# GpSimd's weight instructions cut into pieces of 128 columns, in a three-stage transformer block on eight cores

## The chip, the cores and the metric

The kernel runs on one Trainium2 chip, on 8 cores at once. Each core has a matrix engine (TensorE, PE in the profile), a vector engine (VectorE, DVE), a scalar engine (ScalarE, ACT), a general one (GpSimd, POOL) and SyncE (SP), which starts the transfers from memory here. The engines run side by side, each through its own queue in order, and wait for each other on semaphores. The on-chip memories are SBUF, which all engines reach, and PSUM, into which TensorE writes its products.

The metric is the time of one execution in microseconds, of the slowest core; the median of several runs counts.

## What is computed

The reference is one block of three parts, each with a residual and a layer norm behind it:

```python
x = _layernorm(x + _L0_attn_ref(x, cond, Wq, bq, Wkv, bkv, Wp, bp), axis=-1)
x = _layernorm(x + _L0_xattn_ref(x, ctx_2048, ln_w, ..., wproj, ...), axis=-1)
x = _layernorm(x + _L0_ffn_ref(x, ln1_w, ..., W_in_base, W_up_base, W_down), axis=-1)
```

The first part is attention with 16 heads of 32, with queries, keys, values and probabilities quantised to 8 bits. The second normalises x, quantises it to FP8, projects it with FP8 weights that have a scale each (`wq`, `wk`, `wv` for a self-attention, `wqx` and an unquantised `w_kv_x` for a cross-attention; 16 query heads in 8 groups of 128), normalises queries and keys head by head, and projects both results with `wproj`:

```python
xq = _div_clamp_fp8(x, in_scale)
return jnp.einsum('bsi,oi->bso', xq * in_scale, wq) * w_scale
```

The third is a causal attention of 16 heads whose result modulates the gate of a feed-forward network of width 2048; gate, up and down projection are plain products. All of it is float32 outside the quantised places.

## The kernel before

Each core holds 256 tokens as two tiles of 128 rows and 512 columns, and all 8 cores run the same program with three stages: `first_attention` (tiles named `s_...`), `second_attention` (`at_...`) and `feed_forward` (`ff_...`). TensorE multiplies in the type fp32r, which rounds its operands. To keep float32 precision, a weight is used as two addends: its rounded **high part** and the **low part**, which is weight minus high part. Every product is then taken with both.

`WeightStream` carries the weights of all stages. They come in slots of 128 rows and 1024 columns, through a ring `raw` (`sh_raw`) of 8 slots. A slot has two halves: half 0, 512 columns, goes to `q` (`sh_w_q`, for queries), half 1 to `kv` (`sh_w_kv`, for keys and values). `q[0]` and `kv[0]` are the high parts, `q[1]` and `kv[1]` the low ones; both are double buffers by unit, and a unit is four slots. Units 0 to 3 are the self-attention's, 4 to 7 the cross-attention's, then come `wproj`, the third stage's query and key weights, gate and up, and down. High parts are written by ScalarE (`split_high`, L274) or VectorE (`split_high_vector`, L227). Low parts are written by `split_low`, which is called with an engine: with a scale that is still to be applied it is one `scalar_tensor_tensor` (L304), without one it is one `tensor_tensor` subtraction (L305). All 48 that GpSimd does are subtractions of 128x512: 44 on `sh_w_kv`, 4 on `sh_w_q`; VectorE does the others.

Unit 1 (slots 4 to 7) is treated ahead of time, while the first attention still runs: `scale_early` multiplies the slot in place (L282 for the 512 columns of queries, L286 for keys and for values, 256 each), `high_early` rounds it (L291), `low_early` subtracts (L295). This is the early block of GpSimd. The semaphores `early_scaled`, `early_high`, `early_ready` and `raw_scaled` count the slots.

Nothing plans the order: each engine's queue is the order in which its loop is written. GpSimd's, as far as the change goes:

- First attention (L493 to L511): the early block for slots 4 to 7, the fold of a small matrix (`sh_a_w`, L482, L484; it reads `s_a_f`, which VectorE writes on L963), then in turn the low part of slot 4's half 1, `inverse_deviations(0)`, slot 5's, `inverse_deviations(1)`, slots 6 and 7. `inverse_deviations` computes `s_rstd` (L489) from variances of VectorE, and VectorE's `sh_xn` (L927), the input of the second attention, needs it.
- Second attention: steps n = 1 to 10. In each step stand four deviations, for queries (L1464 and L1468, `at_q_rs`) and for keys (L1475 and L1478, `at_k_rs`), and between them the low parts (`weights_low`) of four slots. VectorE makes the moments that they read and normalises queries and keys with them; TensorE goes on with the result. VectorE also scales the probabilities there: `at_e` (L1620), four of 128x256 for a tile and group.
- Feed-forward (L1866 to L1872): four split products `ff_att` (L1857), with two subtractions of the down projection's weights behind each of the last two, and four more behind them. VectorE takes half 0 of the same slots (L305, `sh_w_q`), and TensorE takes both halves in turn (L2041).

Of the kernel before, what the change touches and what calls it, by code (L numbers as in the profile page):

```python
# [10 lines left out]
ALU = mybir.AluOpType  # L11
# [3 lines left out]
P = 128  # L15
D = 512
KB = D // P
# [42 lines left out]
def f32(ap):  # L60
    return ap.bitcast(F32)
# [65 lines left out]
QCOLS, KCOLS = GP * HPG * HD2, GP * HD2  # L127
# [13 lines left out]
LOADED = GU_UNIT * KB - 1 + RAWS  # L141


class WeightStream:


# [130 lines left out]
    def scale_early(self, pool, s):  # L277

        nc, i, k = self.nc, s - KB, s % KB
        pool.wait_ge(self.raw_in[s], 16)  # L280
        raw = self.raw[:, s, :]
        nc.gpsimd.tensor_scalar(raw[:, 0:QCOLS], raw[:, 0:QCOLS], self.scale[:, 0, 0, k:k + 1], 1.0, ALU.mult, ALU.mult  # L282
                                ).then_inc(self.early_scaled, 1)
        for kind in range(2):
            cut = raw[:, QCOLS + kind * KCOLS:QCOLS + (kind + 1) * KCOLS]
            last = nc.gpsimd.tensor_scalar(cut, cut, self.scale[:, 0, 1 + kind, k:k + 1], 1.0, ALU.mult, ALU.mult)  # L286
        last.then_inc(self.raw_scaled[1], 1)

    def high_early(self, pool, s):
        pool.wait_ge(self.early_scaled, s - KB + 1)  # L290
        self.nc.gpsimd.tensor_copy(self.q[0][:, 1, s % KB, :], self.raw[:, s, 0:QCOLS]).then_inc(self.early_high, 1)  # L291

    def low_early(self, pool, s):
        pool.wait_ge(self.early_high, s - KB + 1)
        self.nc.gpsimd.tensor_tensor(self.q[1][:, 1, s % KB, :], self.raw[:, s, 0:QCOLS], f32(self.q[0][:, 1, s % KB, :]),  # L295
                                     ALU.subtract).then_inc(self.early_ready, 1)

    def split_low(self, eng, ops, s, half):
        eng.wait_ge((self.q_hi_ready, self.kv_hi_ready)[half], s + 1 if half else self.q_count(s))
        if self.prescaled(s, half):  # L300
            eng.wait_ge(self.raw_scaled[half], PRESCALED[half].index(s) + 1)
        for src, hi, lo, scale in self.parts(s, half):
            scale = None if self.prescaled(s, half) else scale
            last = (ops.scalar_tensor_tensor(lo, src, scale, f32(hi), ALU.mult, ALU.subtract)  # L304
                    if scale is not None else ops.tensor_tensor(lo, src, f32(hi), ALU.subtract))  # L305
        last.then_inc((self.kv_split(s) if half else self.q_split(s))[0], 1)
# [2118 lines left out]
```

## Time and profile before

| | us |
| --- | --- |
| median of 3 runs (424.77 to 426.08) | 425.08 |
| the profiled execution | 425.07 |
| its span on core 3, the slowest | 423.3 |
| spans of the eight cores | 419.0 to 423.3 |
| TensorE busy | 372.8 (88%) |
| VectorE busy | 328.4 (78%) |
| ScalarE busy | 260.2 (61%) |
| GpSimd busy | 162.2 (38%) |
| GpSimd's subtractions of `sh_w_kv`, 44 | 63.6, mean 1.459 |
| VectorE's subtractions of `sh_w_q`, 24 | 26.3, mean 1.114 |

The profile is of one execution, on its slowest core. Busy time is a sum over instructions; how far an engine sets the end is read from the chain that ended last, which follows the work back from the last instruction, and from what an engine waited for. A window of the profile gives busy times in one stretch of time, with TensorE's granted clock as a share of full speed (1.00 is 2.4 GHz, 0.50 is 1.2). A timeline row is a run of like instructions in order: its start, how long the run lasts, and in brackets how long the engine had been idle and whose work ended that.

### The profile page before, as it was taken

The numbers are of one execution on the slowest core, as the hardware profiler recorded it, in microseconds if no ns is written. First come the engines' busy times: TensorE is split into PE (matmuls) and PEld (weight loads), VectorE is DVE, ScalarE is ACT, GpSimd is POOL, SyncE is SP. The second block draws the span as 40 slices with busy tenths as digits, with TensorE's granted clock in tenths as the row PEclk, the third lists the DMA queues.
The fourth block names the chain that finished last, engine by engine and source line by source line (L and its number), as shares of the span: only waits on it lengthen the run. The fifth ranks groups of instructions, "written<-read, shape, count | busy, mean of one in ns | idle before, by whom it ended". The sixth has DMA issues, their size and how long they took to land.

```text
span 423.3 us, 6854 instructions; the slowest of 8 cores (419.0 to 423.3 us)
## 1 busy us (share of the span) xinstructions
PE 372.8 (88%) x2217; PEld 302.8 (72%) x2217; DVE 328.4 (78%) x819; ACT 260.2 (61%) x606; POOL 162.2 (38%) x201
## 2 busy tenths in 40 slices
PE   3795669899749798999999998989999999999992
PEld 1383446698638586777777775767799889999881
DVE  0699799795889998987978878989859777675742
ACT  1326959654755687686868587785545778757600
POOL 1440960071752263655944432641400000027840
PEclk9999555676988999999999999999999999998998
DMA  7986503353042532324143324416453221084001
GB/s 173 300 260 203 190 1 120 130 168 131 2 146 76 175 102 99 113 88 150 51 151 115 116 65 151 141 64 221 173 138 99 58 94 52 6 243 155 0 2 50
DMA packets 22098, 50.51 MB, mean 119 GB/s; under 512 B 3664, under 2 KB 5248, under 8 KB 22016
## 3 DMA queue, kind: packets, MB, share of 16 engines
q1 hardware_dynamic: 22064, 50.08, 37.5%
q8 instruction: 18, 0.29, 0.3%
q14 instruction: 16, 0.13, 0.1%
HBM read 49.50 MB, written 0.52 MB: 118 GB/s over the span
## 4 chain that ended last, share of the span: by engine, by line
PE 41%; DVE 22%; issue 14%; POOL 10%; ACT 8%; DMA 2%; SPq 1%; POOLq 0%; ACTq 0%; DVEq 0%
PE at_pq_ps L1154 4%; PE at_pkv_ps L1181 4%; PE ff_s_ps L1976 3%; PE ff_pT_ps L1976 3%; PE at_o_ps L1257 3%; PE ff_f_ps L2041 3%; PE ff_m_ps L2041 3%; POOL sh_w_kv L305 2%; PE ff_f_ps L1976 2%; DMA sh_raw<-in_wq 2%; PE at_s_ps L1229 2%; PE s_pT_ps L527 2%; POOL at_q_rs L1468 2%; DVE sh_w_q L304 2%; PE s_pT_ps L1287 2%
## 5 line engine op out<-in xcount | busy, mean ns | idle before, releaser
L305 POOL TENSOR_TENSOR sh_w_kv<-sh_raw,sh_w_kv 128x512 fp32r<-128x512 f32 x44 | 63.6, 1459 | 44.1 <-ACT sh_w_kv L274 43.9
L1368 ACT ACTIVATE at_e<-at_s_ps,at_nmax 128x256 f32<-128x256 f32 x64 | 29.7, 486 | 15.6 <-DVE at_nmax L1606 15.6
L1154 PE MATMUL at_pq_ps<-sh_w_q,at_xq 128*128 128x512 f32 x128 | 35.5, 424 | 1.7 <-issue 1.0
L1857 POOL TENSOR_TENSOR ff_att<-sh_xn,ff_att 128x512 fp32r<-128x512 f32 x4 | 5.4, 1371 | 70.2 <-ACT ff_att L2155 70.2
L1229 PEld LDWEIGHTS at_s_ps<-at_k_f,at_q_f 128*128 128x128 f32 x128 | 24.1, 190 | 11.1 <-issue 8.6
L1229 PE MATMUL at_s_ps<-at_k_f,at_q_f 128*128 128x256 f32 x128 | 30.4, 380 | 1.4 <-ACT at_e L1368 1.3
L1257 PE MATMUL at_o_ps<-at_pT,at_v_f 128*128 128x512 f32 x64 | 30.1, 593 | 0.0
L1154 PEld LDWEIGHTS at_pq_ps<-sh_w_q,at_xq 128*128 128x128 f32 x128 | 24.7, 202 | 6.9 <-issue 1.2
L274 ACT CAST sh_w_kv<-sh_raw 128x512 fp32r<-128x512 f32 x44 | 27.6, 632 | 2.6 <-PE s_q_ps L632 2.4
L305 DVE TENSOR_TENSOR sh_w_q<-sh_raw,sh_w_q 128x512 fp32r<-128x512 f32 x24 | 26.3, 1114 | 2.7 <-ACT sh_w_q L274 2.7
L1176 PE MATMUL at_pkv_ps<-sh_w_kv,at_xq 128*128 128x256 f32 x128 | 18.8, 304 | 9.4 <-DVE at_kn L1597 9.4
L1176 PEld LDWEIGHTS at_pkv_ps<-sh_w_kv,at_xq 128*128 128x128 f32 x128 | 17.4, 207 | 12.1 <-DVE at_kn L1597 12.0
L1339 ACT COPY at_v_f<-at_pkv_ps 128x256 f32<-128x256 f32 x16 | 6.0, 374 | 28.9 <-PE at_pkv_ps L1176 13.4
L1620 DVE TENSOR_SCALAR at_e<-at_e,at_rden 128x256 f32<-128x256 f32 x64 | 23.2, 425 | 0.6
L1585 DVE TENSOR_SCALAR at_qn<-at_pq_ps,at_q_mv,at_q_rs 128x128 f32<-128x128 f32 x64 | 21.6, 400 | 1.9 <-POOL at_q_rs L1468 1.9
L717 ACT ACTIVATE s_e_f<-s_s_ps,s_nmax,s_q_s 128x256 f32<-128x256 f32 x32 | 18.0, 572 | 6.8 <-DVE s_nmax L888 6.8
L1464 POOL TENSOR_SCALAR at_q_ve<-at_q_mv 128x4 f32<-128x4 f32 x16 | 3.5, 219 | 47.9 <-DVE at_q_mv L1561 47.8
L1273 PE MATMUL at_pq_ps<-sh_w_q,at_xq 128*128 128x512 f32 x64 | 20.6, 403 | 0.0
L1606 DVE TENSOR_REDUCE at_nmax<-at_s_ps 128x4 f32<-128x1024 f32 x16 | 19.5, 1217 | 1.4 <-PE at_s_ps L1229 1.4
L1181 PE MATMUL at_pkv_ps<-sh_w_kv,at_c_hi 128*128 128x512 f32 x64 | 20.3, 398 | 0.1
L1246 PE MATMUL at_pT_ps<-sh_ident,at_e 128*128 128x128 f32 x128 | 16.9, 275 | 3.7 <-ACT at_k_f L1357 2.2
L1246 PEld LDWEIGHTS at_pT_ps<-sh_ident,at_e 128*128 128x128 f32 x128 | 14.3, 141 | 8.0 <-DVE at_e L1620 4.1
(305 smaller groups left out, 1078.8 us busy)
## 6 DMA issues: line engine op xcount, KB each, us to landing
sh_raw<-in_w_self SPq DMA_DIRECT2D x16, 512.0 KB, 7.4
sh_raw<-in_w_cross SPq DMA_DIRECT2D x16, 512.0 KB, 3.3
sh_raw<-in_wproj SPq DMA_DIRECT2D x16, 512.0 KB, 3.5
sh_raw<-in_w_gu SPq DMA_DIRECT2D x16, 512.0 KB, 4.2
sh_raw<-in_w_down SPq DMA_DIRECT2D x8, 512.0 KB, 7.2
sh_raw<-in_wqk SPq DMA_DIRECT2D x4, 512.0 KB, 4.2
sh_raw<-in_wkv SPq DMA_DIRECT2D x4, 256.0 KB, 6.9
sh_raw<-in_wq SPq DMA_DIRECT2D x4, 256.0 KB, 8.0
```

The lines of the kernel that those rows point to most:

```text
L274: last = nc.scalar.mul(hi, src, scale) if scale is not None else nc.scalar.copy(hi, src)
L305: if scale is not None else ops.tensor_tensor(lo, src, f32(hi), ALU.subtract))
L1154: last = nc.tensor.matmul(pq_ps[j][:, :], xq8[:, 3 * kind, k, j * P:(j + 1) * P], w[:, d % 2, k, :], start=(k == 0 and y == 0), stop=(k == ...
L1176: last = nc.tensor.matmul(pkv_ps[:, cut], xq8[:, 1 + i, k, tok], w[:, d % 2, k, cut], start=(k == 0 and y == 0), stop=(k == KB - 1 and y = ...
L1181: last = nc.tensor.matmul(pkv_ps[:, :], c[:, k, tok], w[:, d % 2, k, :], start=(k == 0 and y == 0), stop=(k == KB - 1 and y == 2))
L1229: last = nc.tensor.matmul(s_ps[:, i, :], q_f[:, d % 2, u, i * P:(i + 1) * P], k_f[:, d % 2, keys], start=True, stop=True)
L1246: last = nc.tensor.transpose(pT_ps[:, kt, i, :], e[u][:, i, kt * P:(kt + 1) * P], ident[:, :])
L1257: last = nc.tensor.matmul(o_ps[:, :, :].rearrange("p h t -> p (h t)"), v_f[:, d % NV, kt, cols], pT[:, kt, :, :].rearrange("p i c -> p (i ...
L1368: last = nc.scalar.activation(e[u][:, i, :], s_ps[:, i, :], ACT.Exp, bias=nmax[u][:, i:i + 1], accum_out=den[u][:, i:i + 1])
L1620: last = nc.vector.tensor_scalar(e[u][:, i, :], e[u][:, i, :], rden[u][:, i:i + 1], None, ALU.mult)
L1976: last = nc.tensor.matmul(dst, (W.q, W.kv)[which][w][:, unit % 2, k, c:c + P], xT[z][:, k, :], start=(clear and k == 0 and n == 0), stop=( ...
L2041: last = nc.tensor.matmul(d_ps[j][:, :], a_r[y][:, f, j * P:(j + 1) * P], ws[z][:, unit % 2, s % KB, :], start=(f == 0 and n == 0), stop=( ...
```

## The change

A new function cuts a tile into slices of 128 columns (`P`), and GpSimd's instructions on weights are issued once per slice. In `scale_early` that is the part of 512 columns, while the two of 256 stay; in `high_early` and `low_early` all of it; in `split_low` only where the engine is GpSimd. A semaphore is raised by the last slice alone, so every wait stays where it was and counts the same. The data and the arithmetic are the same. GpSimd gets 180 instructions more: 12 of the early block become 48, and 48 subtractions become 192.

```diff
--- before.py
+++ after.py
@@ -139,6 +139,10 @@
 PRESCALED = [range(2 * KB, 3 * KB), range(KB, 2 * KB)]
 
 LOADED = GU_UNIT * KB - 1 + RAWS
+
+
+def pieces(ap):
+    return [ap[:, c:c + P] for c in range(0, ap.shape[-1], P)]
 
 
 class WeightStream:
@@ -279,8 +283,9 @@
         nc, i, k = self.nc, s - KB, s % KB
         pool.wait_ge(self.raw_in[s], 16)
         raw = self.raw[:, s, :]
-        nc.gpsimd.tensor_scalar(raw[:, 0:QCOLS], raw[:, 0:QCOLS], self.scale[:, 0, 0, k:k + 1], 1.0, ALU.mult, ALU.mult
-                                ).then_inc(self.early_scaled, 1)
+        for cut in pieces(raw[:, 0:QCOLS]):
+            last = nc.gpsimd.tensor_scalar(cut, cut, self.scale[:, 0, 0, k:k + 1], 1.0, ALU.mult, ALU.mult)
+        last.then_inc(self.early_scaled, 1)
         for kind in range(2):
             cut = raw[:, QCOLS + kind * KCOLS:QCOLS + (kind + 1) * KCOLS]
             last = nc.gpsimd.tensor_scalar(cut, cut, self.scale[:, 0, 1 + kind, k:k + 1], 1.0, ALU.mult, ALU.mult)
@@ -288,18 +293,24 @@
 
     def high_early(self, pool, s):
         pool.wait_ge(self.early_scaled, s - KB + 1)
-        self.nc.gpsimd.tensor_copy(self.q[0][:, 1, s % KB, :], self.raw[:, s, 0:QCOLS]).then_inc(self.early_high, 1)
+        for hi, src in zip(pieces(self.q[0][:, 1, s % KB, :]), pieces(self.raw[:, s, 0:QCOLS])):
+            last = self.nc.gpsimd.tensor_copy(hi, src)
+        last.then_inc(self.early_high, 1)
 
     def low_early(self, pool, s):
         pool.wait_ge(self.early_high, s - KB + 1)
-        self.nc.gpsimd.tensor_tensor(self.q[1][:, 1, s % KB, :], self.raw[:, s, 0:QCOLS], f32(self.q[0][:, 1, s % KB, :]),
-                                     ALU.subtract).then_inc(self.early_ready, 1)
+        for lo, src, hi in zip(*(pieces(t) for t in (self.q[1][:, 1, s % KB, :], self.raw[:, s, 0:QCOLS], self.q[0][:, 1, s % KB, :]))):
+            last = self.nc.gpsimd.tensor_tensor(lo, src, f32(hi), ALU.subtract)
+        last.then_inc(self.early_ready, 1)
 
     def split_low(self, eng, ops, s, half):
         eng.wait_ge((self.q_hi_ready, self.kv_hi_ready)[half], s + 1 if half else self.q_count(s))
         if self.prescaled(s, half):
             eng.wait_ge(self.raw_scaled[half], PRESCALED[half].index(s) + 1)
-        for src, hi, lo, scale in self.parts(s, half):
+        cuts = self.parts(s, half)
+        if ops is self.nc.gpsimd:
+            cuts = [(a, b, c, scale) for src, hi, lo, scale in cuts for a, b, c in zip(pieces(src), pieces(hi), pieces(lo))]
+        for src, hi, lo, scale in cuts:
             scale = None if self.prescaled(s, half) else scale
             last = (ops.scalar_tensor_tensor(lo, src, scale, f32(hi), ALU.mult, ALU.subtract)
                     if scale is not None else ops.tensor_tensor(lo, src, f32(hi), ALU.subtract))
```

Line numbers behind line 141 shift: L282 becomes L287, L286 L291, L291 L297, L295 L303, L305 L316, and the lines of the stages behind move by 11. No other engine's instructions change.

GpSimd's queue in the early block, the first two slots, before:

```order
22 L282 TENSOR_SCALAR sh_raw<-sh_raw,sh_w_scale 128x512
23 L286 TENSOR_SCALAR sh_raw<-sh_raw,sh_w_scale 128x256 x2
24 L291 CAST sh_w_q<-sh_raw 128x512
25 L282 TENSOR_SCALAR sh_raw<-sh_raw,sh_w_scale 128x512
26 L286 TENSOR_SCALAR sh_raw<-sh_raw,sh_w_scale 128x256 x2
27 L291 CAST sh_w_q<-sh_raw 128x512
28 L295 TENSOR_TENSOR sh_w_q<-sh_raw,sh_w_q 128x512
```

and with the change:

```order
22 L287 TENSOR_SCALAR sh_raw<-sh_raw,sh_w_scale 128x128 x4
23 L291 TENSOR_SCALAR sh_raw<-sh_raw,sh_w_scale 128x256 x2
24 L297 CAST sh_w_q<-sh_raw 128x128 x4
25 L287 TENSOR_SCALAR sh_raw<-sh_raw,sh_w_scale 128x128 x4
26 L291 TENSOR_SCALAR sh_raw<-sh_raw,sh_w_scale 128x256 x2
27 L297 CAST sh_w_q<-sh_raw 128x128 x4
28 L303 TENSOR_TENSOR sh_w_q<-sh_raw,sh_w_q 128x128 x4
```

Scaling, rounding and subtraction of a slot have become four instructions each, one behind the other; the order of the steps is the same.

GpSimd's queue at the end of the first attention, where `s_rstd` is what VectorE's `sh_xn` waits for, before:

```order
45 L305 TENSOR_TENSOR sh_w_kv<-sh_raw,sh_w_kv 128x512
46 L489 TENSOR_TENSOR s_rstd<-s_ve,s_neg_half 128x1 x2
47 L305 TENSOR_TENSOR sh_w_kv<-sh_raw,sh_w_kv 128x512
48 L489 TENSOR_TENSOR s_rstd<-s_ve,s_neg_half 128x1 x2
49 L305 TENSOR_TENSOR sh_w_kv<-sh_raw,sh_w_kv 128x512 x2
```

and with the change:

```order
45 L316 TENSOR_TENSOR sh_w_kv<-sh_raw,sh_w_kv 128x128 x4
46 L500 TENSOR_TENSOR s_rstd<-s_ve,s_neg_half 128x1 x2
47 L316 TENSOR_TENSOR sh_w_kv<-sh_raw,sh_w_kv 128x128 x4
48 L500 TENSOR_TENSOR s_rstd<-s_ve,s_neg_half 128x1 x2
49 L316 TENSOR_TENSOR sh_w_kv<-sh_raw,sh_w_kv 128x128 x8
```

Four subtractions stand ahead of each pair of `s_rstd` now, in place of one.

GpSimd's queue in the second step of the second attention, from the subtraction ahead of `at_k_rs` (keys) to the next query deviation (L1464, then L1475), before:

```order
60 L305 TENSOR_TENSOR sh_w_q<-sh_raw,sh_w_q 128x512
61 L1475 TENSOR_SCALAR at_k_ve<-at_k_mv 128x2
62 L1478 TENSOR_TENSOR at_k_rs<-at_k_ve,at_half 128x2
63 L305 TENSOR_TENSOR sh_w_q<-sh_raw,sh_w_q 128x512 x3
64 L1464 TENSOR_SCALAR at_q_ve<-at_q_mv 128x4
```

and with the change:

```order
60 L316 TENSOR_TENSOR sh_w_q<-sh_raw,sh_w_q 128x128 x4
61 L1486 TENSOR_SCALAR at_k_ve<-at_k_mv 128x2
62 L1489 TENSOR_TENSOR at_k_rs<-at_k_ve,at_half 128x2
63 L316 TENSOR_TENSOR sh_w_q<-sh_raw,sh_w_q 128x128 x12
64 L1475 TENSOR_SCALAR at_q_ve<-at_q_mv 128x4
```

Twelve pieces stand ahead of the next deviation for queries, in place of three subtractions.

## Rows read from the trace of the kernel before

**Rows 1.** Page, part 4: the chain that ended last, by engine.

```profile
PE 41%; DVE 22%; issue 14%; POOL 10%; ACT 8%; DMA 2%; SPq 1%; POOLq 0%; ACTq 0%; DVEq 0%
```

**Rows 2.** Windows of core 3, columns as in the first line, (x) instructions.

```profile
core 3: us, PE busy (x) PEld busy (x) DVE busy (x) ACT busy (x) POOL busy (x), PEclk, DMA share, GB/s
42.00:68.00 26.00, 17.98 (x116) 12.72 (x116) 22.66 (x53) 20.87 (x53) 17.94 (x28) 0.50 0.25 82
84.00:104.00 20.00, 19.53 (x96) 17.89 (x95) 14.83 (x45) 11.13 (x24) 8.23 (x11) 0.66 0.47 159
104.00:126.00 22.00, 13.65 (x86) 11.43 (x85) 17.93 (x65) 13.41 (x25) 13.82 (x18) 0.94 0.17 54
126.00:249.00 123.00, 117.72 (x584) 91.79 (x585) 107.01 (x346) 87.29 (x215) 59.72 (x79) 0.98 0.34 111
249.00:300.00 51.00, 47.87 (x218) 36.01 (x217) 45.16 (x87) 34.34 (x80) 21.05 (x20) 1.00 0.47 155
```

**Rows 3.** Lines (ns min/median/max, first and last start); then timeline (start, us).

```profile
L282 POOL TENSOR_SCALAR sh_raw<-sh_raw,sh_w_scale x4: 685/692/1125, 42.0 to 52.8; 128x512 f32<-128x512 f32 x4
...
L286 POOL TENSOR_SCALAR sh_raw<-sh_raw,sh_w_scale x8: 472/476/962, 42.7 to 53.9; 128x256 f32<-128x256 f32 x8
...
L291 POOL CAST sh_w_q<-sh_raw x4: 603/698/793, 43.8 to 54.6; 128x512 fp32r<-128x512 f32 x4
...
L295 POOL TENSOR_TENSOR sh_w_q<-sh_raw,sh_w_q x4: 1262/1268/1696, 46.7 to 56.4; 128x512 fp32r<-128x512 f32 x4
...
L1523 POOL TENSOR_TENSOR sh_vm_w<-sh_xn,sh_vm_w x4: 732/754/788, 203.4 to 205.6; 128x256 fp32r<-128x256 f32 x4
...
55.19 2.49 POOL L295 TENSOR_TENSOR sh_w_q<-sh_raw,sh_w_q 128x512 fp32r<-128x512 f32 x2
```

**Rows 4.** Timeline, VectorE and GpSimd, down-projection.

```profile
395.50 9.87 DVE L305 TENSOR_TENSOR sh_w_q<-sh_raw,sh_w_q 128x512 fp32r<-128x512 f32 x6 [1.21 <-ACT sh_w_q L274]
...
396.27 10.26 POOL L305 TENSOR_TENSOR sh_w_kv<-sh_raw,sh_w_kv 128x512 fp32r<-128x512 f32 x6
```

**Rows 5.** Timeline, VectorE, at the end of the early block.

```profile
54.23 3.47 DVE L963 TENSOR_SCALAR s_a_f<-s_a,sh_w_ln 128x16 f32<-128x16 f32 x4
```

**Rows 6.** Timeline, all engines, 84 to 91 us; in brackets idle time and releaser.

```profile
84.24 1.29 POOL L305 TENSOR_TENSOR sh_w_kv<-sh_raw,sh_w_kv 128x512 fp32r<-128x512 f32 x1 [23.98 <-ACT sh_w_kv L274]
...
84.72 1.49 DVE L304 SCALAR_TENSOR_TENSOR sh_w_kv<-sh_raw,sh_w_scale,sh_w_kv 128x256 fp32r<-128x256 f32 x2
...
88.08 1.40 POOL L489 TENSOR_TENSOR s_rstd<-s_ve,s_neg_half 128x1 f32<-128x1 f32 x2
...
88.89 0.55 DVE L927 TENSOR_SCALAR sh_xn<-sh_x,s_mv,s_rstd 128x512 f32<-128x512 f32 x1 [0.44 <-POOL s_rstd L489]
```

**Rows 7.** Timeline, GpSimd, 110 to 121 us.

```profile
111.86 1.29 POOL L305 TENSOR_TENSOR sh_w_q<-sh_raw,sh_w_q 128x512 fp32r<-128x512 f32 x1
...
114.17 4.14 POOL L305 TENSOR_TENSOR sh_w_q<-sh_raw,sh_w_q 128x512 fp32r<-128x512 f32 x3
120.30 0.19 POOL L1464 TENSOR_SCALAR at_q_ve<-at_q_mv 128x4 f32<-128x4 f32 x1 [1.98 <-DVE at_q_mv L1561]
```

**Rows 8.** Chain of waits, 249 to 300 us; then timelines of VectorE and TensorE.

```profile
255.22 2.96 DVE at_e L1620 x4
258.19 0.60 DVE sh_w_q L305
...
271.16 3.23 DVE at_e L1620 x4
...
138.39 1.14 DVE L1620 TENSOR_SCALAR at_e<-at_e,at_rden 128x256 f32<-128x256 f32 x4
...
264.15 1.97 PE L1229 MATMUL at_s_ps<-at_k_f,at_q_f 128*128 128x256 f32 x8 [1.26 <-ACT at_e L1368]
...
281.74 0.98 PE L1246 MATMUL at_pT_ps<-sh_ident,at_e 128*128 128x128 f32 x7 [1.41 <-DVE at_e L1620]
```

**Rows 9.** Timeline, TensorE, down-projection.

```profile
409.36 0.84 PE L2041 MATMUL ff_f_ps<-sh_w_kv,ff_att 128*128 128x512 f32 x3
```

## The prediction, made before the changed kernel was run

> **What bounds the kernel now.** I read the chain that ended last first: TensorE makes 41% of it, VectorE 22%, GpSimd 10% [rows 1]. It has no single bound, so the stages come next [rows 2]. From 126 to 249 us TensorE is busy 117.7 of 123 us and nothing that GpSimd or VectorE gains or loses there moves the end as long as it stays inside their idle time (GpSimd is busy 59.7 of 123). Three stretches are different: 42 to 68 us, where TensorE is busy 18 of 26 us; 104 to 126 (13.7 of 22); and 249 to 300 us, where VectorE is busy 45.2 of 51. There the views of single instructions decide.
>
> The profiled execution took 425.07 us, its slowest core spans 423.3, and 1.8 lie around it. The median of the runs is 425.08, so the sum is made on 425.1.
>
> **What a piece costs.** GpSimd's subtraction takes 1.262 us for 512 columns and 0.732 for 256 [rows 3]: 2.07 ns a column, with 0.20 fixed. Two of 512 columns follow in 2.49 [rows 3], so the second starts 1.22 after the first, 0.04 less than its duration. A piece of 128 is then 0.47 long, spaced 0.43, and four take 1.72 in place of 1.22: **+0.50**. The scaling is 0.685 for 512 columns and 0.472 for 256 [rows 3], hence 0.37 for 128, spaced 0.34; four make 1.35 for 0.66: **+0.69**. The rounding (0.60) has no second size in these rows; its price lies between none and the scaling's, and I take +0.4. In all 48 late subtractions (`split_low`) add 24 us to GpSimd and the early block 4 x (0.69 + 0.4 + 0.5) = 6.4. GpSimd is busy for less than half of the long stretch [rows 2], so the question is only where it is late.
>
> **What a piece does to VectorE.** While GpSimd subtracts, instructions of VectorE that read two SBUF tensors, or scale one SBUF tensor, stretch. In the down-projection the two take turns: six subtractions of GpSimd in 10.26 us beside six of VectorE [rows 4], a pair every 1.71. VectorE's alone takes 0.60 [rows 8], so GpSimd holds it off for 1.11 of its 1.22, near its 512 x 2.07 = 1.06 of data. For a piece that makes 0.30. Short VectorE instructions get through one for each of GpSimd's: four of 16 columns take 3.47 us [rows 5] beside a rounding and two subtractions, 0.60 and 2.49 long [rows 3]. With pieces one gets through every 0.43 to 0.47. So a single collision becomes cheap (at most 0.3 instead of 1.1), but there are four pieces to collide with, and together they last longer. VectorE gains where few of its instructions meet GpSimd, and not where every one does.
>
> The Trainium skill says it more strictly (SBUF — State Buffer, Who interferes with whom): the pair of ports that the two engines share is given for a whole instruction, and the other engine blocks fully. The turns of [rows 4] agree on whose turn it is; but with 1.22 + 0.60 = 1.82 held in full, a pair would take 1.82, and it takes 1.71. By the rule a piece would block for 0.43; by the row for 0.30.
>
> **Part by part, in order of time.**
>
> *42 to 68 us.* GpSimd's early block ends at 57.7 before [rows 3] and would end near 64, then the four folds. Nothing waits for its results: GpSimd sits idle 24.0 us before its next subtraction [rows 6]. VectorE bounds this stretch from 53 us. Its four tiny `s_a_f` scalings take 3.47 us [rows 5], two of them held for a subtraction each; at 0.45 per piece they take about 1.7: −1.8. But the block now lies over VectorE's next 6.5 us too: I count some 10 instructions that read SBUF twice or scale it, at 0.1 to 0.3 each and half of them covered (+1.2), and four tiny ones (`sh_lnq` and its neighbours) and a few more until 64 (+1.3). Sum +0.7, between −1.8 (the stall goes, the rest hides) and +2.0.
>
> *84 to 89 us.* Here GpSimd itself is the path. Its queue is: the subtraction for slot 4 at 84.24, two `s_rstd`, a second subtraction, two more `s_rstd` at 88.08, and VectorE's last `sh_xn` starts at 88.89, released by them [rows 6]; TensorE's transposes follow. Each subtraction ahead of an `s_rstd` adds 0.50. VectorE's two `sh_w_kv` instructions, which took 1.49 beside the first [rows 6], now get in between the pieces and push GpSimd back by up to 0.3 each less what overlaps: +0.3; `sh_xn` of row tile 0 does the same to the second: +0.1. **+1.4**, from +1.0 to +1.6. TensorE is at 19.5 of 20 us from here on, so it is paid in full.
>
> *104 to 126 us.* The subtraction at 111.86 stands ahead of the `at_k_rs` that VectorE and TensorE wait for (+0.5). The three from 114.17 last 4.14 [rows 7]; 12 pieces, four of them alternating with VectorE's four `sh_w_kv`, last 12 x 0.43 + 4 x 0.2 = 6.0, from 114.65 to 120.6. The next deviation starts at 120.30 after 1.98 idle [rows 7]. So all but +0.35 is covered: **+0.4**, from 0 to +0.9.
>
> *126 to 249 us.* GpSimd never has more than two subtractions in a row here, +1.0, and is idle for half of the stretch [rows 2]; after nearly each group it waits for VectorE's moments, as at 120.30 in [rows 7], before the next deviation. Once, near 206, it comes with no idle time, but VectorE is busy then. **0.** If that cover were gone, 0.5 each time.
>
> *249 to 300 us.* VectorE is the chain, and TensorE idles 1.26 at 264.15 and 1.41 at 281.74 for it [rows 8]. `at_e` took 2.96 and 3.23 where it takes 1.14 alone [rows 8]. Eight at 0.17 more than their 0.285 make two times 1.8. That is 1.15 and 1.4 less; of it 0.5 and 0.3 go back, since the pieces left over meet the subtraction and quantising behind. −0.6 and −1.1. From 281.6 on, four subtractions become 16 pieces over VectorE's quantising; TensorE works without a gap there and VectorE, which TensorE waits for shortly at the end of the stretch, comes a little earlier: −0.35. Sum **−2.05**, between −0.5 and −3.0 (both of TensorE's gaps and the 0.35).
>
> *388 to 423 us.* TensorE takes GpSimd's last half slot at 409.36 [rows 9], and the ones before it at distances of two or three groups of products. VectorE now gets through between pieces, once per 0.9, and finishes early; GpSimd, with 24 pieces from 396.27, yields six times 0.6 less its waiting: the six half slots at about 399.9, 402.7, 404.5, 406.2, 407.9, 409.65. The last is **+0.3** late, from 0 to +0.9.
>
> Sum: 0.7 + 1.4 + 0.4 + 0 − 2.05 + 0.3 = +0.75, 425.8 us.
>
> **Rivals.** *Every instruction of VectorE's counts (faster).* If a piece mostly falls into VectorE's own pauses, the early stall goes (−1.8), the 84 us queue costs only the columns (+1.0), the gaps at 264 and 281 and the lateness at the end of the stretch close (−3.0), and nothing is late at the end: 421.3. For it: `at_k_mv`, `at_q_st` and whatever reads PSUM run through GpSimd's work unstretched. Against it: the turns of [rows 4]. Half of it gives 423.5. Chance 0.2.
>
> *A piece holds VectorE as long as it lasts, or costs GpSimd more than the line through 256 and 512 says (slower).* Place: every run of pieces with VectorE close behind. Then the four `at_e` cost 4 x 0.43 = 1.7, as much as now: 249 to 300 us gives 0 to −0.5; the early stretch +2.5; 84 us +1.7; 104 us +0.8; the end +0.9. That is +5.4 to +5.9, up to 431; half way 428. It decides from about 0.40 of hold per piece on, where the gain at `at_e` falls under the 1.8 of the two queues. This is where the Trainium skill's rule of whole instructions leads, by the section named above. Chance 0.27.
>
> *TensorE's clock.* It is granted 0.66 in 84 to 104 us, a mix of 1.2 and 2.4 GHz, and 0.50 before 68 [rows 2]. With the gap ahead of its transposes longer by 1.4, it may return to 2.4 GHz later or sooner. A mean of 0.66 over 20 us is 13.6 us at 1.2 GHz, for work that takes 6.8 at 2.4; if the return moves by a quarter of that, the time moves by 1.7, and later would give 427.5. Chance 0.08.
>
> **Chances.** The forecast's own case has 0.45; what a measurement of this kernel can tell from no change is about 0.3%, 1.3 us. Its own range is 424.2 to 427.3. Slower takes the second and third rivals; faster the first. The range of 8 in 10 reaches half-way into both, 422.3 to 429.3.
>
> **What would show it.** GpSimd's pieces at 0.47 (right) or over 0.6; the second `s_rstd` pair near 89.5; `s_a_f` near 1.7; `at_e` at 255 and 271 near 1.8 each, and TensorE's gaps at 264 and 281 near 0.65 and 0.3 (0.6 and 1.1 less); GpSimd's last pieces at 409.6. It is wrong if `at_e` stays near 3 us, or if the quantising before 288 us stretches so far that `sh_x` L1700 comes later than TensorE needs.

## The result, and the profile after

The changed kernel takes 428.28 us (median of 8 runs, 425.74 to 429.87) against 425.7 for the kernel before beside it. The medians are 2.6 us apart; the estimate that carries an interval, and that I use from here on, is a ratio of 1.0049, with a 95% interval of 1.0029 to 1.0070. That is +2.1 us (1.2 to 3.0), slower by more than what can be told from no change. The profiled execution took 428.74; its slowest core, again core 3, spans 426.9.

In some executions several cores get a lower TensorE clock and take longer, so times are compared without these executions, and spans only between cores whose mean granted clock is 0.905 or more, called undisturbed below.

The same views as in [rows 1] and [rows 2], of the changed kernel. First the chain that ended last, by engine:

```profile
PE 45%; DVE 19%; issue 13%; POOL 11%; ACT 7%; DMA 2%; SPq 1%; POOLq 0%; ACTq 0%; DVEq 0%
```

Then the windows of core 3, laid around the same work as in [rows 2]; their ends are shifted as far as that work has moved:

```profile
core 3: us, PE busy (x) PEld busy (x) DVE busy (x) ACT busy (x) POOL busy (x), PEclk, DMA share, GB/s
42.40:70.70 28.30, 17.74 (x117) 12.72 (x117) 23.42 (x53) 20.80 (x53) 25.04 (x62) 0.50 0.23 74
87.40:108.20 20.80, 19.49 (x95) 17.85 (x94) 14.14 (x44) 11.13 (x24) 10.36 (x22) 0.67 0.48 152
108.20:130.40 22.20, 13.95 (x86) 11.32 (x84) 16.06 (x65) 13.62 (x25) 16.00 (x30) 0.93 0.17 52
130.40:253.30 122.90, 117.47 (x583) 91.48 (x584) 106.82 (x346) 87.39 (x215) 71.05 (x139) 0.98 0.35 111
253.30:303.20 49.90, 48.03 (x220) 36.41 (x219) 43.48 (x87) 34.24 (x79) 30.03 (x56) 1.00 0.51 157
```

The first stretch lasts 28.3 us where it lasted 26, the second 20.8 for 20, the last 49.9 for 51. TensorE, VectorE and ScalarE run the same instructions in each, and TensorE's and ScalarE's busy times stay within 0.4 us of what they were. GpSimd's has grown everywhere, by 2.1 to 11.3 us. VectorE's has grown by 0.8 in the first stretch and fallen by 1.7 to 1.9 in the third and the last. So the loss is made before 68 us and around 88, and about a third of it comes back after 250.

The price of a piece, as in [rows 3], per line:

```profile
L287 POOL TENSOR_SCALAR sh_raw<-sh_raw,sh_w_scale x16: 366/369/1050, 41.5 to 58.1; 128x128 f32<-128x128 f32 x16
...
L297 POOL CAST sh_w_q<-sh_raw x16: 282/289/543, 44.2 to 60.8; 128x128 fp32r<-128x128 f32 x16
...
L303 POOL TENSOR_TENSOR sh_w_q<-sh_raw,sh_w_q x16: 446/450/901, 50.2 to 64.9; 128x128 fp32r<-128x128 f32 x16
```

These are the sizes that the line through 256 and 512 columns gave: 0.37 for a scaling, 0.45 for a subtraction (0.47 was forecast). Four roundings take 0.99 for 0.60, the +0.4 that was taken.

VectorE and GpSimd in the timeline where the early block meets VectorE's run, the counterpart of [rows 5]. Two rows of the kernel before that [rows 5] lacks come first, then VectorE and GpSimd with the change:

```profile
53.81 0.16 DVE L888 TENSOR_TENSOR s_nmax<-s_mx,s_q_s 128x2 f32<-128x2 f32 x1
...
59.42 0.48 DVE L227 TENSOR_SCALAR sh_w_q<-sh_raw,sh_w_scale 128x512 fp32r<-128x512 f32 x1
```

```profile
53.95 2.85 DVE L899 TENSOR_TENSOR s_nmax<-s_mx,s_q_s 128x2 f32<-128x2 f32 x1
...
57.15 0.84 DVE L974 TENSOR_SCALAR s_a_f<-s_a,sh_w_ln 128x16 f32<-128x16 f32 x4
...
59.82 1.61 DVE L231 TENSOR_SCALAR sh_w_q<-sh_raw,sh_w_scale 128x512 fp32r<-128x512 f32 x1
```

```profile
53.25 0.93 POOL L291 TENSOR_SCALAR sh_raw<-sh_raw,sh_w_scale 128x256 f32<-128x256 f32 x2
54.13 0.99 POOL L297 CAST sh_w_q<-sh_raw 128x128 fp32r<-128x128 f32 x4
55.10 1.68 POOL L303 TENSOR_TENSOR sh_w_q<-sh_raw,sh_w_q 128x128 fp32r<-128x128 f32 x4
56.77 2.23 POOL L287 TENSOR_SCALAR sh_raw<-sh_raw,sh_w_scale 128x128 f32<-128x128 f32 x4
```

Here is what the prediction did not see. `s_a_f` has shrunk from 3.47 us to 0.84. But the instruction two places ahead of it, an `s_nmax` of two columns that took 0.16 us in the kernel before, takes 2.85: it is shut out over four roundings and four subtractions, and gets in when GpSimd turns to its next scalings. And the scaling of `sh_w_q` takes 1.61 for 0.48, over the next four roundings and a little past them. The chain of waits has it on the path:

```profile
53.95 0.04 DVE s_nmax L899
53.99 2.73 issue
56.72 0.51 DVE s_p_q L904
```

A second thing stands in the traces of the other cores. The 3.47 us of [rows 5] are those of core 3, and of core 7. On the other six cores of the kernel before, the four `s_a_f` take 0.67, because the early block lies a little differently beside them:

```profile
57.54 0.67 DVE L963 TENSOR_SCALAR s_a_f<-s_a,sh_w_ln 128x16 f32<-128x16 f32 x4
```

That is core 0. With the change the four take 0.84 to 1.49 on all eight. So the stall that the change was to remove was there on two cores of eight (on 6 of the 40 cores whose early block is whole, in five kernels), while on core 0, for instance, GpSimd's last subtractions lay over `s_p_q` instead, which takes 1.56.

The queue of `s_rstd`, as in [rows 6]:

```profile
87.63 2.08 POOL L316 TENSOR_TENSOR sh_w_kv<-sh_raw,sh_w_kv 128x128 fp32r<-128x128 f32 x4 [19.87 <-ACT sh_w_kv L278]
...
90.72 1.87 POOL L316 TENSOR_TENSOR sh_w_kv<-sh_raw,sh_w_kv 128x128 fp32r<-128x128 f32 x4
...
92.55 1.16 POOL L500 TENSOR_TENSOR s_rstd<-s_ve,s_neg_half 128x1 f32<-128x1 f32 x2
93.13 0.55 DVE L938 TENSOR_SCALAR sh_xn<-sh_x,s_mv,s_rstd 128x512 f32<-128x512 f32 x1 [1.68 <-POOL s_rstd L500]
```

From the first subtraction to that `sh_xn` it was 4.65 us and is 5.50. On all eight cores TensorE's first transposes behind it come 6.10 to 6.13 us after the first subtraction, where they came 5.26 or 5.27 after: +0.84.

GpSimd as in [rows 7], and then VectorE and TensorE as in [rows 8]:

```profile
118.84 5.82 POOL L316 TENSOR_TENSOR sh_w_q<-sh_raw,sh_w_q 128x128 fp32r<-128x128 f32 x12
124.74 0.19 POOL L1475 TENSOR_SCALAR at_q_ve<-at_q_mv 128x4 f32<-128x4 f32 x1
```

```profile
259.63 1.75 DVE L1631 TENSOR_SCALAR at_e<-at_e,at_rden 128x256 f32<-128x256 f32 x4
...
275.02 1.90 DVE L1631 TENSOR_SCALAR at_e<-at_e,at_rden 128x256 f32<-128x256 f32 x4
```

```profile
268.08 1.10 PE L1240 MATMUL at_s_ps<-at_k_f,at_q_f 128*128 128x256 f32 x4 [0.89 <-ACT at_e L1379]
...
285.17 1.09 PE L1257 MATMUL at_pT_ps<-sh_ident,at_e 128*128 128x128 f32 x8 [0.91 <-DVE at_e L1631]
```

The twelve pieces use up the 1.98 us that GpSimd idled before, and the deviation follows with no idle time. The four `at_e` take 1.75 and 1.90 where they took 2.96 and 3.23, but TensorE's idle times fall only from 1.26 and 1.41 to 0.89 and 0.91.

Last the down-projection, as in [rows 4] and [rows 9]:

```profile
398.72 3.97 DVE L316 TENSOR_TENSOR sh_w_q<-sh_raw,sh_w_q 128x512 fp32r<-128x512 f32 x4 [1.21 <-ACT sh_w_q L278]
...
399.49 10.75 POOL L316 TENSOR_TENSOR sh_w_kv<-sh_raw,sh_w_kv 128x128 fp32r<-128x128 f32 x19
...
412.61 0.84 PE L2052 MATMUL ff_f_ps<-sh_w_kv,ff_att 128*128 128x512 f32 x3
```

VectorE's four subtractions take 3.97 us, one per 0.99 where it was 1.71.

### The profile page after: what moved, and what is told of

It reads as the page before. It is cut to its first block, busy times and chain, and to the rows that moved or that the text cites. A ratio compares the mean times of both kernels' runs of the same rounds, so it can differ in the third digit from the quotient of the medians.

```text
span 426.9 us, 7034 instructions; the slowest of 8 cores (420.7 to 426.9 us)
## 1 busy us (share of the span) xinstructions
PE 374.4 (88%) x2217; PEld 303.6 (71%) x2217; DVE 321.2 (75%) x819; ACT 260.7 (61%) x606; POOL 199.2 (47%) x381
## 4 chain that ended last, share of the span: by engine, by line
PE 45%; DVE 19%; issue 13%; POOL 11%; ACT 7%; DMA 2%; SPq 1%; POOLq 0%; ACTq 0%; DVEq 0%
PE at_pq_ps L1165 4%; PE at_pkv_ps L1192 4%; POOL sh_w_kv L316 3%; PE at_o_ps L1268 3%; PE ff_s_ps L1987 3%; PE ff_pT_ps L1987 3%; PE ff_f_ps L2052 3%; PE ff_m_ps L2052 3%; PE at_pq_ps L1284 3%; PE ff_f_ps L1987 2%; DMA sh_raw<-in_wq 2%; PE at_s_ps L1240 2%; PE s_pT_ps L538 2%; POOL at_q_rs L1479 2%; PE at_pT_ps L1257 2%
## 5 line engine op out<-in xcount | busy, mean ns | idle before, releaser
L316 POOL TENSOR_TENSOR sh_w_kv<-sh_raw,sh_w_kv 128x128 fp32r<-128x128 f32 x176 | 90.2, 546 | 32.3 <-ACT sh_w_kv L278 32.0
L316 DVE TENSOR_TENSOR sh_w_q<-sh_raw,sh_w_q 128x512 fp32r<-128x512 f32 x24 | 20.3, 855 | 3.3 <-ACT sh_w_q L278 3.3
L1631 DVE TENSOR_SCALAR at_e<-at_e,at_rden 128x256 f32<-128x256 f32 x64 | 21.1, 392 | 0.6
L1475 POOL TENSOR_SCALAR at_q_ve<-at_q_mv 128x4 f32<-128x4 f32 x16 | 3.5, 219 | 36.7 <-DVE at_q_mv L1572 36.4
L1284 PE MATMUL at_pq_ps<-sh_w_kv,at_xq 128*128 128x512 f32 x64 | 19.8, 391 | 0.0
L1389 ACT COPY at_pT<-at_pT_ps 128x1024 f32<-128x1024 f32 x16 | 16.5, 1032 | 5.3 <-PE at_pT_ps L1257 5.3
```

The lines of the kernel that those rows point to most:

```text
L1284: last = nc.tensor.matmul(pq_ps[j][:, :], cat_q[:, s % RING, h * SEQ + j * P:h * SEQ + (j + 1) * P], w[:, par, k, :], start=(s == 0 and h ...
```

## Experiments

Times were often too few or too scattered, so I rely on the traces above all: the same instruction of VectorE is looked up in two traces, and the difference of its start times is followed from stage to stage. It is counted from `s_v_s` at 39.4 us and read at two places, at `sh_w_kv` at 66.8 us ("at 67 us") and at `s_st` at 83.6 us, just ahead of the queue of `s_rstd` ("at 84 us"). Both are means of eight cores; up to there the granted clock is as low on every core of every kernel (0.50 to 0.58), so none is left out. A single core scatters by about 1 us even where nothing is changed ahead, so a kernel's mean has a standard error of 0.1 to 0.4. "249 to 299" is what is gained or lost in that stretch; it agrees on all undisturbed cores within 0.05.

| kernel | at 67 us | at 84 us | first subtraction to transposes | 249 to 299 |
| --- | --- | --- | --- | --- |
| before | 0 | 0 | 5.26 | 0 |
| the change | +2.00 | +1.90 | 6.11 | −1.09 |
| early block alone | +1.57 | +1.66 | 5.26 to 6.2 | 0.00 |
| early block alone, again | +2.00 | +2.13 | 5.26 (one core 5.40) | −0.01 |
| late subtractions alone | −0.16 | −0.13 | 6.11 | −1.11 (4 cores) |
| the change, slots 4 and 5 whole | +1.84 | +2.04 | 5.26 (6 cores) | −1.10 |
| last 12 subtractions | +0.01 | +0.30 | 5.26 to 5.9 | −1.10 |
| early: subtractions | +0.09 | +0.04 | | −0.01 |
| early: roundings | +0.48 | +0.65 | | −0.01 |
| early: scalings | +1.09 | +1.06 | | −0.02 |
| early block, paced | −0.71 | −0.16 | | 0.01 |
| last 12, of 256 columns | −0.27 | −0.14 | | −0.26 |
| last 12, of 64 columns | +0.13 | +0.14 | | −0.32 |
| paced, and last 12 | −0.83 | −0.14 | | −1.12 |

Four kernels leave the early block whole (32 cores): −0.07 at 67 us and +0.04 at 84, with a standard error of 0.15. Four cut all of it (32 cores): +1.85 and +1.93, with 0.17. So the cut early block costs **1.9 us**, and none of it comes back before 84 us.

**The early block alone, and the late subtractions alone.** The first has `split_low` whole, the second the three early functions:

```diff
-        if ops is self.nc.gpsimd:
+        if False:
```

> Pieces in the early block alone; the 48 late subtractions are whole. Theory A (stage by stage): VectorE's work before 68 us comes 1.3 to 2.4 us later than in the kernel before, and nothing gives it back, so this kernel is slower by about 1.8 us (427.5 against 425.7), nearly the whole loss of the change. Theory B (the late pieces cost it, the early ones are hidden by the slack before 68 us): within 0.5 us of the kernel before. If A holds, the trace shows VectorE's s_nmax near 53 us at 1.4 to 3 us and the scaling of sh_w_q near 59 us at 1.6 us, as with the whole change.

> Pieces in the 48 late subtractions alone; the early block is whole. Theory A: +0.84 us between the subtraction ahead of s_rstd and TensorE's first transposes, +0.2 in 104 to 126, -1.1 in 249 to 300, 0 at the end: together the kernel before within 0.3 us. Theory B: as slow as the whole change, +2 us or more.

The early block alone: undisturbed cores span 422.1 us (standard error 0.5) against 420.4 (0.2) of the kernel before. Run again for its time:

> The early block in pieces and nothing else, once more for its time, since the first one had too few undisturbed executions. Theory A (the early block carries the loss and nothing gives it back): 1.8 to 2.1 us over the kernel before, a ratio of 1.004 to 1.005. Theory B: within 0.5 us.

427.67 against 425.93 us, a ratio of 1.0038 (1.0018 to 1.0059): +1.6 us, a little less than the 1.8 to 2.1 expected. The late ones alone: undisturbed cores span 420.8 us (0.3) against 420.4 (0.2), the ratio of times is 0.9974 with a wide interval, 0.9853 to 1.0094. Theory A holds and B falls: the early block carries the loss, and the late pieces come out near zero (+0.4 by the spans, with a standard error of 0.4), a loss of 0.84 and 0.2 us and a gain of 1.1. On the four cores of the first early kernel that are not undisturbed (mean clock 0.88) the way to the transposes is 5.8 to 6.2 us; that this is the clock's doing is argued from the other four (5.26 or 5.27), not tried.

**The subtractions ahead of `s_rstd` whole.**

```diff
-        if ops is self.nc.gpsimd:
+        if ops is self.nc.gpsimd and s not in (KB, KB + 1):
```

> The whole change, but with the subtractions of slots 4 and 5 (the two ahead of the s_rstd pairs) whole. Theory A: the way from the first of them to TensorE's first transposes falls back from 6.1 to 5.3 us, and the time falls by 0.8 us against the whole change, to about +1.3 over the kernel before. Rival C: what is lost there is a matter of the clock, and the time does not follow the 0.8: it stays at +2 or falls by 1.7 or more.

On the six undisturbed cores the way is 5.26 or 5.27 us again: the 0.84 is GpSimd's queue. The time could not be compared, only the cores: 421.8 (0.5), which cannot tell A from C. The traces say that C is not empty. In the two kernels whose subtractions ahead of `s_rstd` are cut (the change, and the late subtractions alone), the granted clock from 84 to 104 us is 0.67 to 0.69 on all ten undisturbed cores. In the other kernels, the kernel before among them, it is 0.74 to 0.90 on 30 of 74 such cores, and the way from the last `sh_xn` to 126 us takes 35.95 us there against 36.67 on the 44 others. So lateness here may also cost an early return of the clock, some 0.3 us in the mean (30 of 74 times 0.72). No experiment separates it. What the pieces do at the end is seen in this kernel beside the early one of the same series: TensorE's last products come 0.30 to 0.33 us later on all eight cores, and the shift arises in the last groups of products of the down-projection.

**The last twelve subtractions of the second attention.**

```diff
+        if ops is self.nc.gpsimd and 9 * KB <= s < DOWN_UNIT * KB:
```

> Pieces only in the last 12 subtractions of the second attention (slots 36 to 47, 249 to 288 us), everything else whole. Theory A: VectorE's at_e near 255 and 271 us and the quantising near 283 stretch less, TensorE's gaps there shrink, and the time falls by 1.1 us against the kernel before, to about 424.6. Rival D: the gain seen in this stretch exists only because the stages ahead ran late (work was waiting), and this kernel is within 0.3 us of the kernel before.

−1.08 to −1.15 us on every core, and undisturbed cores span 419.4 us (0.3) against 420.4 (0.2). The ratio of its times, 0.9865 (0.9806 to 0.9923), rests on two executions and would mean 5.8 us, five times what the traces and spans show; I do not use it. Rival D falls: the gain needs no lateness ahead of it.

**One kind of piece at a time in the early block.** Each of three kernels cuts one function alone; late subtractions are whole.

> Of the early block only the four subtractions (L303) are cut, everything else whole. Theory L (length: every piece that lies beside VectorE's run from 59 us costs in proportion): the block is 4 x 0.5 = 2 us longer than 15.8, and VectorE at 67 us is 0.5 us later than in the kernel before. Theory H (holding: VectorE gets in between pieces of a subtraction, and it is the short roundings that shut it out): a collision costs at most one piece, and VectorE is not later at all, perhaps 0.5 us earlier; no scaling of sh_w_q over 0.7 us.

> Of the early block only the four roundings (L297) are cut. The block gets 4 x 0.45 = 1.8 us longer. Theory L: 0.5 us later at 67 us. Theory H: VectorE cannot get in between roundings of 0.24 us each, so a scaling of sh_w_q or an s_nmax that meets them takes 1.4 us or more on some cores; VectorE is 0.5 to 1.1 us later on those cores and unchanged on the others.

> Of the early block only the four scalings (L287) are cut. By what the subtractions alone (+0.25 us at 67 us) and the roundings alone (+0.8) cost, the scalings would cost 1.0 us if the three add up to the 2.1 of the whole block. If instead the loss is the joint one (only the row of twelve cut instructions without a wait shuts VectorE out), the scalings alone cost 0.3 or less, and no s_nmax over 1.1 us.

Against −0.07, the subtractions cost 0.2 us, the roundings 0.5, the scalings 1.2; together 1.9 where the whole block costs 1.9, so they add up within their errors (0.3 each). The scalings alone gave a ratio of 1.0024 (1.0002 to 1.0045), the subtractions alone 1.0000 (0.9934 to 1.0065); for the roundings only spans can be compared, 421.4 us (0.4) against 420.8 (0.2). With the subtractions cut, the largest scaling of `sh_w_q` on any core is 0.68 us. With the roundings cut it is 1.48 or 1.49 on five cores and 0.47 on three, which looks like theory H. VectorE on core 3 of that kernel:

```profile
58.75 1.49 DVE L231 TENSOR_SCALAR sh_w_q<-sh_raw,sh_w_scale 128x512 fp32r<-128x512 f32 x1
```

and GpSimd:

```profile
55.79 1.45 POOL L297 CAST sh_w_q<-sh_raw 128x128 fp32r<-128x128 f32 x4
57.22 2.74 POOL L303 TENSOR_TENSOR sh_w_q<-sh_raw,sh_w_q 128x512 fp32r<-128x512 f32 x2
```

These rows contradict that reading: the roundings are over at 57.2, and what holds the scaling from 58.75 on is the second of two whole subtractions, which ends at 59.96. The cut roundings only moved it there. The same length (1.48) is found on three cores with the scalings alone cut. So these two kernels speak for the length of the block, theory L, as long as something in it holds VectorE for long.

The kernel with the scalings alone cut shows one thing more. On its core 7 the `s_nmax` near 54 us takes 2.26 us, beside GpSimd instructions that are not cut:

```profile
53.88 2.26 DVE L899 TENSOR_TENSOR s_nmax<-s_mx,s_q_s 128x2 f32<-128x2 f32 x1
```

```profile
54.26 0.61 POOL L297 CAST sh_w_q<-sh_raw 128x512 fp32r<-128x512 f32 x1
54.83 1.26 POOL L303 TENSOR_TENSOR sh_w_q<-sh_raw,sh_w_q 128x512 fp32r<-128x512 f32 x1
```

It gets in neither between the two nor ahead of the rounding. So being shut out over several instructions in a row does not need short ones. In the five kernels with a whole early block, though, the longest `s_nmax` on 40 cores is 1.16 us.

**The early block paced.** Everything early is cut, and GpSimd waits for each of a tile's pieces before it starts the next (the file is cut at the dots):

```diff
+            n += 1
+            if n < 4:
+                self.paced(pool, last)
...
+    def paced(self, pool, ins):
+        self.paces += 1
+        ins.then_inc(self.early_pace, 1)
+        pool.wait_ge(self.early_pace, self.paces)
```

> The early block in pieces as in the change (late ones whole), but GpSimd waits on a semaphore for each piece before it starts the next, so that between two pieces it holds nothing. The block gets longer than 24.0 us by 36 times 0.05 to 0.1, to about 27. Theory H: VectorE's s_nmax near 53 us and the scaling of sh_w_q near 59 fall to one piece's hold, under 0.9 us each, on all cores, in place of up to 3.1 and 1.6. Theory L: they stay as long, since the blocks of GpSimd are what they meet, and VectorE at 67 us is later than with the unpaced pieces (over +1.9).

VectorE on core 3:

```profile
52.82 0.34 DVE L915 TENSOR_TENSOR s_nmax<-s_mx,s_q_s 128x2 f32<-128x2 f32 x1
53.09 0.41 DVE L920 TENSOR_SCALAR s_p_q<-s_e_f 128x512 f16<-128x512 f32 x1
...
56.32 0.67 DVE L232 TENSOR_SCALAR sh_w_q<-sh_raw,sh_w_scale 128x512 fp32r<-128x512 f32 x1
```

and GpSimd:

```profile
53.79 1.83 POOL L301 CAST sh_w_q<-sh_raw 128x128 fp32r<-128x128 f32 x4
```

The early block is the longest of all, 28.7 us where it was 15.8 whole and 23.9 cut. Yet on all eight cores no `s_nmax` takes over 0.39 us and no scaling of `sh_w_q` over 0.69, and VectorE is *earlier* at 67 us than in the kernel before. By length alone it had to be later than in the unpaced one. But this is only half of the account, as the lead does not last. The same differences, split at `s_mx` at 58.3 us (means of all cores; 32, 32 and 16):

| early block | to 53.8 us | 53.8 to 58.3 | 58.3 to 66.8 | 66.8 to 84 | sum |
| --- | --- | --- | --- | --- | --- |
| whole | +0.08 | −0.17 | +0.01 | +0.11 | +0.04 |
| cut | −0.97 | +0.74 | +2.08 | +0.08 | +1.93 |
| cut and paced | −1.09 | −1.07 | +1.38 | +0.62 | −0.15 |

Behind 58.3 us the paced block costs as much as the unpaced one, 2.0 against 2.2 us up to 84 (standard error 0.15), only partly later, since it lies longer beside VectorE. There the length decides, theory L, and letting VectorE in between the pieces saved nothing. What pacing saves, 1.8 us, it saves between 53.8 and 58.3, where VectorE without it is shut out at `s_nmax` and its neighbours: theory H. Both theories are right, each in its part. At 84 us the paced kernels are at −0.15 (0.17) and the whole ones at +0.04 (0.16), so the paced block is worth nothing that can be told against leaving the block whole. The undisturbed cores agree: 420.9 us (0.35) against 420.8 (0.2).

**Other sizes for the last twelve.** Pieces of 256 and of 64 columns in place of 128:

> As the run with the last 12 subtractions of the second attention in pieces, but pieces of 256 columns (two each). One collision holds VectorE for half a subtraction, 0.55 us in place of 1.1, and GpSimd loses 0.2 us in place of 0.5 per subtraction. If the gain of 1.1 us comes from the shorter hold alone, this gives 0.6; if GpSimd's lengthening took a part of it back, it gives as much or more, 1.1 to 1.5.

> The last 12 subtractions of the second attention in pieces of 64 columns (eight each), everything else whole. By the two sizes in the trace a piece takes 0.33 us, spaced 0.29, so a subtraction 2.3 us in place of 1.72 with 128 columns and 1.22 whole. If the hold of one piece decides, the four at_e near 255 and 271 us take 1.5 us in place of 1.8 and the gain of 249 to 299 us grows from 1.1 to about 1.3. If the length that GpSimd adds decides (VectorE gives back behind at_e what it gained there), the gain falls to 0.8 or less.

With 256 columns the gain is 0.26, less than either reading gave, and the ratio 0.9992 (0.9937 to 1.0047): the four `at_e` near 255 and 271 still take 2.35 and 2.98 us. Three of the first four and all of the second four are stretched there, by 0.3 to 0.6 us each, where with whole subtractions two of each four are, by 0.8 to 1.1. With 64 the four `at_e` take 1.47 and 1.49, as the hold of a piece has it, and TensorE has gained 2.06 us by the transposes near 278. Then it loses 1.7 of it:

```profile
278.48 1.09 PE L1257 MATMUL at_pT_ps<-sh_ident,at_e 128*128 128x128 f32 x8 [0.77 <-DVE at_e L1631]
292.95 0.70 PE L1284 MATMUL at_pq_ps<-sh_w_q,at_xq 128*128 128x512 f32 x2 [1.61 <-issue]
```

```profile
278.14 14.71 POOL L316 TENSOR_TENSOR sh_w_kv<-sh_raw,sh_w_kv 128x64 fp32r<-128x64 f32 x32 [2.16 <-ACT sh_w_kv L278]
```

GpSimd's last four subtractions end at 292.85, and TensorE, whose queue waits for the low part of each slot before its products, starts 0.1 later after 1.61 us of idle time. The kernel ends level: 0.9992 (0.9972 to 1.0013). Both my alternatives are right in turn, the hold for the first eight subtractions and the length for the last four. A mixture (64 columns for slots 36 to 43, wider pieces for 44 to 47) was not tried.

**The parts that gain, together.**

> The two parts that gained: the early block in pieces with a wait after each piece, and the last 12 subtractions of the second attention in pieces; all other late subtractions whole. If the parts add up: VectorE 0.4 us earlier at 67 us and another 1.1 us from 249 to 299 us, so 1.5 us under the kernel before. Rival: the 0.4 is lost again before 84 us, since TensorE waits there for work that VectorE does not set, or the longer block (28.7 us) ends too late; then 1.1.

423.28 us against 425.19, a ratio of 0.9960 (0.9940 to 0.9981): −1.7 us (−0.8 to −2.6), where 1.5 was expected; its undisturbed cores span 419.3 us (0.1) against 420.6 (0.1). It is faster than the kernel before. In its trace VectorE is at −0.83 at 67 us but at −0.14 (0.29) at 84 us, and it gains 1.12 from 249 to 299. So the number agrees with the sum, and the trace with the rival: the early lead is lost before 84 us, and 1.1 of the gain is the last twelve subtractions. The time cannot tell 1.1 from 1.5. That the twelve alone would be as fast was not run in a series that can show it.

## Why the prediction was right or wrong

The time, 428.28, lies in the range of 422.3 to 429.3, but at its upper side, and that is partly luck: the range holds it because it reached half-way into the rivals, and because errors of the sum undid each other. The forecast's own case (424.2 to 427.3, no change that can be told) is not what happened. The measured +2.1 us lies at the half way of the second rival, and its mechanism, VectorE held longer than the 0.30 of a piece, is in part what the runs show, at `s_nmax` and `sh_w_q` but not at `at_e`.

*42 to 68 us, +0.7 forecast, +1.9 measured, at the upper bound of 2.0.* This step failed, and the term that failed is the −1.8 at `s_a_f`. The other term, +2.5 for VectorE's run behind the block, is about right: 2.1 behind 58.3 us. The −1.8 was read from core 3 alone, where the four `s_a_f` fell from 3.47 to 0.84 us, more than forecast. On six of eight cores there was no such stall to remove. In the mean of all cores 1.05 us is gained ahead of 53.8, where the forecast had nothing, and between 53.8 and 58.3 VectorE loses 0.9. There fails the sentence that a short VectorE instruction gets through one for each of GpSimd's: an `s_nmax` waited 1.4 us or more on six of eight cores, up to 3.1, and just behind 59 us the scaling of `sh_w_q` took 1.6 on five, where I counted a piece's hold once per instruction.

*84 to 89 us, +1.4 forecast, +0.84 measured.* The place and the mechanism are right, the size was too large, below my lower bound of 1.0. From the first subtraction to the second it took 0.60 more (3.09 us in place of 2.49), where 0.5 + 0.3 was costed. From the second to the third it took only 0.24 more (2.86 in place of 2.62), where 0.5 + 0.1 was costed: `sh_xn` of the first row tile no longer stands across the second pair of `s_rstd`, which takes 1.16 us where it took 1.40 [rows 6].

*104 to 126 us, +0.4 forecast, +0.2 measured.* Right: of twelve pieces, 5.82 us long where 6.0 was worked out, nearly all is covered by the idle time of [rows 7].

*126 to 249 us, 0 forecast.* VectorE comes 0.2 us earlier with the change (0.12 to 0.31 over the cores), and on the undisturbed cores of the two other kernels with the pieces of this stretch (0.13 to 0.37).

*249 to 300 us, −2.05 forecast, −1.1 measured.* `at_e` is right to a tenth (1.75 and 1.90 for 1.8). The term that was mis-sized is what goes back. I gave 0.5 and 0.3. Counted from 249 us on core 3, VectorE's lead behind the first `at_e` group falls from 1.13 to 0.39, behind the second from 1.79 to 0.90, since pieces go on beside its next instructions, at 0.07 to 0.27 each: `at_cat` takes 0.54 for 0.28, the subtraction of `sh_w_q` 0.94 for 0.68. So 0.7 and 0.9 went back. TensorE's idle times therefore fell by 0.37 and 0.50 and not by 0.6 and 1.1. In the last group VectorE's lead grew from 0.90 to 3.8 us near 288 and fell to 1.8 by 292, and 0.6 of that went into waiting for TensorE: the group brought 0.2 where 0.35 was forecast.

*388 to 423 us, +0.3 forecast.* +0.3 between the change with slots 4 and 5 whole and the early block alone, whose clock is 1.00 from 375 to 412 us on core 3. In the pair of profiles of before and after it is 0.0 on core 3; there the clock is 0.89 and 0.83 from 390 to 400 us.

The terms as measured make 1.9 + 0.84 + 0.2 − 0.2 − 1.1 + 0 to 0.3, which is +1.6 to +1.9. Followed straight through the two traces to the end, VectorE is 2.1 us later in the mean of eight cores, and the ratio gave +2.1. The errors of the first and the fifth step, +1.2 and +0.95, are partly undone by that of the second, −0.56.

The rule of the Trainium skill (SBUF — State Buffer, Who interferes with whom) that whoever holds the shared ports holds them for the whole instruction fits who is hit: `s_mx`, a reduction out of PSUM, took 0.67 to 0.69 us beside every kind of piece, as that section says of such instructions, and `s_nmax`, with two inputs in SBUF, did not. A whole piece would be 0.42 of hold in the late stretch; measured there are 0.21 to 0.27 for `at_e`, `at_cat` and the subtraction of `sh_w_q`. For `s_nmax` it was several whole pieces in a row, which is more than one instruction's hold.

The third rival, the clock, is not seen on core 3: it is 0.67 behind 87 us where it was 0.66. Over all cores it is, at some 0.3 us and not 1.7, as told under the experiment on `s_rstd`; whether the cut causes it is open.

## What to carry to other kernels

Cutting an instruction that shuts another engine out pays only where the other engine is late and few of its instructions meet the pieces: here twelve of 60 cuts paid, and the rest cost or brought next to nothing. A cut engine is an engine that works longer, so look at what it meets afterwards, and at the last consumer of its result; the size that is best for a collision (64 columns) can be the worst for that consumer. A wait between the pieces kept VectorE from being shut out for long, for 0.13 us each (36 waits, 4.8 us of block), but the longer block then cost what the wait had saved. And a stall that is read from one core should be looked up on the others before a gain is counted on it.

## What the runs showed of the hardware

A two-column instruction of VectorE stayed shut out for up to 3.1 us, on four cores over seven to ten GpSimd instructions back to back, each spaced less than its own duration (roundings 0.24 apart at 0.29 long, subtractions 0.41 apart at 0.45 long). On one core it stayed out for 2.26 us over a whole rounding and a whole subtraction (0.61 and 1.26 long). With a semaphore wait after each piece, 0.06 to 0.10 us of idle time, the longest was 0.47 on 16 cores. In the down-projection of the changed kernel VectorE's 128x512 subtractions got in behind each of GpSimd's first five pieces, which then took 0.91 to 0.94 us each. Which property makes the difference, the length of VectorE's instruction, its place in its queue or the kinds of GpSimd's neighbours, was not tried.
